# Forming the next batch's pooled inputs ahead of the modulation in an attention and mixture-of-experts kernel

### Which function is being tuned?

```python
h = _layernorm(x) * (1 + ca) + sa
x = x + ga * attention(h)          # level 0 and pooled levels 1 to 4, below
h = _layernorm(x) * (1 + cb) + sb  # "h2" in the kernel
x = x + gb * experts(h)

# attention, level lvl >= 1: q, k are means and v a sum over pairs of the level below
q = q.reshape(q.shape[0], -1, 2, DIM_HEAD).mean(2)
v = v.reshape(v.shape[0], -1, 2, DIM_HEAD).sum(2)
...
# experts
scores = softmax(xt @ router_w); expert_weights, expert_idx = top_k(scores, 2)
h = gelu(xt @ w1, approximate=False) * (xt @ v1); y = h @ w2
```

### What does the change do?

On GpSimd, `pool_h(b + 1)` is put in front of `modulate2(b - 1)`. On ScalarE the copy of the pooled inputs to hC_h is put behind all four evictions of group 0's q and k and behind the exponentials of the preceding group's pooled levels. On VectorE `split_pooled` moves from group 3 of body(b) to the head of the next body. No operation is added or removed, and none changes its size.

```diff
@@ GpSimd, body(b)
                 if tail(b):
                     rstd(b - 1, mv2, rstd2, s_mv2, s_ve2, s_rs2)
-                    if head(b):
-                        modulate2(b - 1)
                 if following(b):
                     pool_h(b + 1)
+                if tail(b) and head(b):
+                    modulate2(b - 1)
@@ ScalarE, group0(b)
                 if head(b):
                     evac_qk(b, 0, 0)
                     evac_qk(b, 0, 1)
+                    evac_qk(b, 0, 2)
+                    evac_qk(b, 0, 3)
+                if tail(b):
+                    both_exps(step - 1, 1)
+                if head(b):
                     act.wait_ge(s_hp, 8 * b + 8)
                     copy(hC_h[:, :, :], hC[:, :, :], s_hch)
-                    evac_qk(b, 0, 2)
-                    evac_qk(b, 0, 3)
-                if tail(b):
-                    both_exps(step - 1, 1)
@@ VectorE, group0(b)
-                if isinstance(b, int) and b == 0:
+                if head(b):
                     split_pooled(b)
-                if head(b):
                     exponents(b, 0, 0)
@@ VectorE, group3(b)
                     exponents(b, 3, 1)
-                    if following(b):
-                        split_pooled(b + 1)
                     weights(b, 3, 1)
```

More of the change, by code:

```diff
@@ L771, in group0 @@
                     evac_qk(b, 0, 1)
-                    act.wait_ge(s_hp, 8 * b + 8)
-                    copy(hC_h[:, :, :], hC[:, :, :], s_hch)
                     evac_qk(b, 0, 2)
@@ L777, in group0 @@
                     both_exps(step - 1, 1)
+                if head(b):
+                    act.wait_ge(s_hp, 8 * b + 8)
+                    copy(hC_h[:, :, :], hC[:, :, :], s_hch)
                 if late(b):
```

### What did one profiled run look like?

The page is one execution under the profiler, slowest core; times in us unless marked ns, Lnnn a source line. Parts: engine busy times, 40 slices in busy tenths (PEclk is TensorE's granted clock), DMA queues, the critical chain, the costliest instruction groups (busy, mean ns, idle before and its releaser), DMA issues.

```text
span 1380.5 us, 39775 instructions
## 1 busy us (share of the span) xinstructions
PE 1219.3 (88%) x14648; PEld 1125.7 (82%) x14649; DVE 821.9 (60%) x2217; ACT 440.9 (32%) x805; POOL 586.8 (43%) x694
## 2 busy tenths in 40 slices
PE   5989989999999999999985449999999999999930
PEld 3878978888889888897874449999999999999920
DVE  5676877977879687787775533333333333333337
ACT  2443434434344343344432112222222222222200
POOL 3444446355653566544633140142250441507645
PEclk9999989999999999999986569999999999999965
DMA  4410030030030300402004221312122121214338
GB/s 161 137 52 2 3 100 33 2 104 28 31 103 2 101 32 2 131 2 86 32 3 143 92 71 36 102 38 101 38 101 101 35 100 40 95 38 131 97 100 268
DMA packets 70208, 99.14 MB, mean 72 GB/s; under 512 B 6544, under 2 KB 62496, under 8 KB 68816
## 3 DMA queue, kind: packets, MB, share of 16 engines
q1 hardware_dynamic: 51472, 58.25, 13.2%
q0 software_dynamic: 8256, 29.76, 6.4%
q10 hardware_dynamic: 10368, 9.44, 2.0%
HBM read 60.55 MB, written 36.88 MB: 71 GB/s over the span
## 4 chain that ended last, share of the span: by engine, by line
PE 74%; DVE 11%; POOL 6%; issue 4%; DMA 2%; ACT 1%; SPq 1%; DVEq 0%; POOLq 0%; ACTq 0%
PE pM L1227 11%; PE pA L938 11%; PE pA L1214 10%; PE pS L1214 10%; PE pA L955 9%; PE pY L1028 5%; PE pM L1069 5%; PE pS L960 3%; PE pY L1238 3%; DVE AT L1343 2%; POOL h L556 2%; PE pM L1059 1%; PE pM L1194 1%; PE pM L1088 1%; DVE x_sb L1289 1%
## 5 line engine op out<-in xcount | busy, mean ns | idle before, releaser
L674 ACT ACTIVATE work<-pA 128x512 f32<-128x512 f32 x224 | 132.0, 596 | 237.5 <-PE pA L938 123.2
L1715 DVE TENSOR_TENSOR YT<-pS,YT 128x704 f32<-128x704 f32 x72 | 64.2, 892 | 199.9 <-ACT YT L880 199.9
L938 PE MATMUL pA<-hT_h,big 128*128 128x512 f32 x512 | 171.4, 401 | 2.5 <-ACT work L674 1.1
L1227 PE MATMUL pM<-big,hT_h 128*128 x864 | 160.9, 286 | 6.4 <-issue 4.4
L1214 PE MATMUL pA<-big,hC_h 128*128 x576 | 147.4, 338 | 1.1 <-DVE hC_l L1702 1.1
L1227 PEld LDWEIGHTS pM<-big,hT_h 128*128 128x128 f32 x864 | 135.2, 189 | 12.5 <-issue 10.3
L1214 PE MATMUL pS<-big,hC_h 128*128 x576 | 138.9, 323 | 0.0
L1343 DVE STREAM_TRANSPOSE AT<-sm 32x256 f32<-32x256 f32 x256 | 111.1, 434 | 46.5 <-PE pY L1028 40.5
L880 ACT ACTIVATE YT<-pA 128x704 f32<-128x704 f32 x72 | 54.7, 760 | 210.1 <-PE pS L1214 210.1
L1227 PE MATMUL pM<-big,hT_l 128*128 x432 | 121.7, 282 | 0.0
L938 PEld LDWEIGHTS pA<-hT_h,big 128*128 128x128 f32 x512 | 96.8, 189 | 28.9 <-issue 3.1
(11 more groups left out here) (221 smaller groups left out, 2973.0 us busy)
## 6 DMA issues: line engine op xcount, KB each, us to landing
expert_rows<-zrow SPq DMA_DIRECT2D x8, 1152.0 KB, 6.8
YT<-dispatched_rows SPq DMA_DIRECT2D x72, 128.0 KB, 2.1
expert_rows<-YT ACTq DMA_DIRECT2D x72, 128.0 KB, 1.7
work<-w POOLq DMA_DIRECT2D x6, 1408.0 KB, 7.2
x_sb<-x SPq DMA_DIRECT2D x8, 512.0 KB, 7.5
xr<-x SPq DMA_DIRECT2D x8, 512.0 KB, 8.1
rows<-mod_rows SPq DMA_DIRECT2D x8, 512.0 KB, 8.7
x_after_attention<-x SPq DMA_DIRECT2D x8, 512.0 KB, 3.1
```

Of the source, the lines that this page charges most:

```text
L674: nc.scalar.activation(dst, src, ACT.Copy).then_inc(s_pe, 1)
L938: last = mm(pA[:, (KD + 7 * g + i) % 2, :], still, moving, start=(k == 0 and m == 0), stop=(k == KD - 1 and m == 2))
L1227: last = mm(pXY[:, 1, 0:D], still, moving, start=(c == 0 and m == 0), stop=(c == FC - 1 and m == 2))
L1715: v.tensor_tensor(hh[:, :, :], p13[1][:, :, 0:FF // 2], gg[:, :, :], ALU.mult).then_inc(s_mu, 1)
```

### What were the times without the change?

| | |
|---|---|
| median of 3 runs | 1383.28 us (1381.05 to 1384.68) |
| the profiled execution's own time | 1382.14 us |
| its span in the profile | 1380.5 us |
| PE (TensorE) busy | 1219.3 us, 88% |
| DVE (VectorE) busy | 821.9 us, 60% |
| POOL (GpSimd) busy | 586.8 us, 43% |
| ACT (ScalarE) busy | 440.9 us, 32% |
| mean granted TensorE clock | 0.938 |

### Faster or slower?

Run time stayed within half a per cent, down by 0.34%.

| | before | after |
|---|---|---|
| median, us (22 runs each) | 1382.53 (1376.86 to 1386.97) | 1377.82 (1372.25 to 1382.46) |
| ratio, 95% interval | | 0.9966 (0.9955 to 0.9977) |
| the profiled execution's own time, us | 1382.14 | 1380.29 |
| its span, us | 1380.5 | 1378.6 |
| mean granted TensorE clock | 0.938 | 0.935 |

What follows compares the result with a forecast made beforehand. TensorE was taken to bound the attention stage. Resuming earlier at six heads (1 to 4.5 us) and 1 us from the clock were summed to 3.5 us less, 1379.8 us; range 1372.5 to 1384.5.

Steps and rivals of the forecast that it cites:

- The bound: Attention stage: TensorE bounds it; its one repeated wait of size is at six batch heads, 2.6 us each, 15.6 in all.
- When the modulated rows would be ready: GpSimd at a batch head: the modulated rows, now last, make h2 complete at about 368.0 to 368.65 us.
- What would wait next: TensorE at each head: transposes h2, resumes projections at 369.1 to 369.7 instead of 369.85 us, idle about 2.1 us.
- GpSimd is held up meanwhile: GpSimd at the head: held up while VectorE is busy until 360.4 us; beside VectorE a modulation took 1.0 us more.
- The clock: TensorE after the head's wait: clock 0.69, 1.5 to 2.7 us lost per head; most drops stay, 1 us gained in all.
- VectorE free 3 us earlier: VectorE at the head gets free some 3 us earlier, but nothing on TensorE waits for it there.
- The other side: VectorE's work beside the modulation holds GpSimd 1 us a batch longer; h2 after 369, about 1386 us; chance of slower 0.09.
- The size: Whole kernel: 3.5 us less, 1379.8 us; chance of faster by over 0.3% 0.41, within 0.3% 0.50.

### Why the time came out near the forecast, and by another road

The measured outcome, 4.7 us less (1382.53 to 1377.82), comes from GpSimd's new order: with that swap alone the kernel took 1375.4 us. The swap has two sides. Forming the pooled inputs first takes away six waits of 2.6 us that TensorE had for ScalarE's evictions, 15.6 us in all. It also makes GpSimd's halvings, the additions that form these inputs, collide with VectorE's work on the next batch's inputs, which gives TensorE six new waits of about 1.65 us, 9.9 us in all. That is 5.7 us less waiting, of which a part is lost again, as the same matmuls take longer. Five batches, from one group of transposes of h2 (the modulated rows) to the sixth, took 447.5 us before and take 444.1 after, 3.4 less: TensorE is idle for 5.4 us less and busy for 2.0 more. The row after, and the row before:

```profile
188.43:632.48 444.05, 433.17 (x6891) 384.54 (x6890) 360.69 (x1130) 177.62 (x360) 242.98 (x355) 0.96 0.16 52
```

```profile
184.91:632.38 447.47, 431.19 (x6892) 382.76 (x6891) 352.07 (x1130) 177.64 (x360) 241.16 (x356) 0.97 0.16 52
```

These 3.4 us are not spread evenly. The first, third and fourth of the five batches, before:

```profile
184.91:278.03 93.12, 88.53 (x1380) 78.30 (x1379) 72.24 (x226) 35.57 (x72) 48.28 (x72) 0.95 0.16 50
366.21:454.36 88.15, 85.27 (x1379) 75.80 (x1378) 69.97 (x226) 35.45 (x72) 48.22 (x72) 0.98 0.16 53
454.36:544.21 89.85, 86.81 (x1380) 77.06 (x1379) 69.94 (x226) 35.67 (x72) 48.22 (x72) 0.96 0.16 52
```

And after:

```profile
188.43:278.69 90.26, 86.86 (x1379) 76.94 (x1378) 73.92 (x226) 35.49 (x72) 48.67 (x71) 0.96 0.16 52
367.13:455.58 88.45, 86.58 (x1380) 76.95 (x1378) 71.69 (x226) 35.53 (x72) 48.57 (x71) 0.96 0.16 52
455.58:544.07 88.49, 86.62 (x1379) 76.92 (x1378) 71.69 (x226) 35.53 (x72) 48.58 (x71) 0.96 0.16 52
```

The third batch stands for the second and the fifth too: such a batch is 0.3 us longer after the change, with 1.0 us less idle time and 1.3 us more matmul time. The gain is in the first and the fourth, where the kernel before had a lower clock (0.95 and 0.96) than in the others (0.98). Why it was lower there is not shown by these runs. So the change in the waits is shown, and its price in slow matmuls too, but how much of the 4.7 us hangs on where the kernel before was slow stays open.

Point by point:

- *The bound.* That TensorE's repeated wait at six heads was the thing at stake was right. It vanished.
- *When the modulated rows would be ready.* The prediction had them complete on GpSimd at 368.0 to 368.65 us at the head that stands at about 360 us in the trace. They were complete at 365.86 in the kernel after, which reaches this head 2.2 us earlier; that is 368.06 in the time of the kernel before, as forecast.
- *What would wait next.* The prediction had TensorE wait some 2.1 us a head for the modulated rows, which come last on GpSimd. This step failed. There is no such wait in the changed kernel: the pause is about 1.65 us, it stands in front of the first projection, and it is for hT_l, which VectorE makes. The failure lies in the step "GpSimd is held up meanwhile": the collision was charged to GpSimd alone, and TensorE was taken to reach the transposes of these rows as early as before. In the trace the collision falls on both engines. VectorE's six operations (four normalisations and two splits) grow from 2.66 to 4.25 us, 1.6 us a head, and three of the halvings grow too (0.62 to 0.66, 0.62 to 1.05 and 0.41 to 0.85), 0.9 us. VectorE's share is on TensorE's path. With the wait, and with four jobs of 7.2 instead of 5.7 us behind it, TensorE reaches the transposes at 367.13, 1.3 us after the modulated rows are complete, so GpSimd's share costs nothing.
- *The proof of the collision.* With the halvings held back until the split was done, VectorE's operations took 1.37 and 1.29 us again, the wait for hT_l went, and the forecast wait for the modulated rows came, 2.6 us at each of six heads; that kernel took 1386.5 us. The wait that the prediction pictured is that of a kernel in which VectorE is not slowed.
- *The clock.* The prediction took the slow stretch at each head for a consequence of the wait, expected most of them to stay, and counted 1 us of gain. In the kernel before the clock was 1.00 for 5.3 us right behind the wait and fell only then. The slow stretches stayed, but not for the reason given: with GpSimd's order put back and the other moves kept, TensorE never paused there, and the clock still fell (0.66 over 365.0 to 369.3 us) behind the routing's matmuls of 8 columns. Behind the new wait there is a further slow stretch (0.52 over 3.5 us), which makes four jobs take 7.2 us where they took 5.7. The term thus had the wrong sign: over five batches the matmuls took 2.0 us more, not less.
- *VectorE free 3 us earlier.* It wasn't: its idle time at the head was 3.52 us for the pooled copy, and is 3.12 for the exponentials, which now stand behind all four evictions on ScalarE. That TensorE had nothing to wait for there held.
- *The other side.* The feared case, VectorE's moved work slowing the modulation, didn't occur: both passes took 2.4 us. The moved split itself met GpSimd's halvings of q and k instead, and took 0.92 us at this head where it took 0.69.
- *The size.* 3.5 us less was forecast and 4.7 measured, as the sum of a shorter wait in another place and slower matmuls. That the number came out near is luck: its terms missed in opposite ways.

What the change left on the table: the modulation put back in front, with the copy behind the evictions and VectorE's split at the head of the next body, took 1363.5 us, 19.4 less than the kernel before in the same comparison (1382.9). In the old order only ScalarE's copy needed the late pooled inputs; the evictions that stood behind it did not. Moving the waiting consumer, together with the split, was worth four times as much as making its producer early. Which of the two moves was needed was not tried apart.

### What carries over to other kernels?

When an engine waits in program order for something late, first look whether what stands behind that wait on the same engine could go ahead of it; here that left TensorE with neither wait, and the collision that was left (the moved split, 1.13 us instead of 0.69) was off its path. Before moving GpSimd's work in time, list what VectorE does in the new place, and charge the overlap to both engines: the one on TensorE's path sets the price. A forecast that gets the total right should still be checked against the list of waits, as two terms can miss in opposite ways, and against the time of single batches, as a gain can sit in a few of them.

### What did the runs show of the hardware?

- GpSimd's additions and VectorE's fp32 operations on SBUF slow each other: beside the halvings a split of 128x512 took 1.10 us instead of 0.69 (twelve in each trace, 0.88 to 1.10 against 0.68 to 0.69), and the halving of 512 to 256 columns took 1.05 instead of 0.62. VectorE's transposes beside the modulation cost it little, if anything: both passes took 2.4 us with them at its side, where a pass that met a split took 3.39.

```profile
L1508 DVE TENSOR_TENSOR hT_l<-hT,hT_h x12: 881/1096/1098, 179.2 to 624.0; 128x512 fp32r<-128x512 f32 x12
```

```profile
L1507 DVE TENSOR_TENSOR hT_l<-hT,hT_h x12: 683/686/689, 177.8 to 625.9; 128x512 fp32r<-128x512 f32 x12
```

  The first row is of the kernel after, the second of the kernel before. The Trainium skill, "SBUF — State Buffer", section "Who interferes with whom", says that the two engines share one pair of ports, which is an exclusive lock; that a VectorE operation with two SBUF inputs contends with a GpSimd one that reads SBUF; and that one in a two-port mode contends too, where whoever issues first has the pair for the whole instruction and the other is blocked. The trace agrees in that the losses are there on both engines, and are gone in the run that keeps the two apart; which port was held no trace shows.
- The granted clock fell without any pause of TensorE. In the fastest variant TensorE had matmuls in flight for all of 358.8 to 369.3 us, and the clock was 0.96 until 365.0 and 0.66 from there to 369.3; ahead of the fall stood scores of 32 and routing matmuls of 8 columns. Behind a pause of 1.62 us that followed such scores it was 0.52 over 3.5 us; behind the same scores without a pause, in the kernel before, it was 1.00.
- The clock differed between batches of one execution that do the same work: in the kernel before the third batch took 88.15 us at 0.98 and the fourth 89.85 at 0.96.
